# Softmax maxima on ScalarE's own queue, turned a slot earlier, and router logits in another bank

## What was changed

SyncE's `place_maxima` goes; `minus_max` on ScalarE waits for its own negation and issues one transfer for each half, and the semaphore counts 16 for each use instead of 32. SyncE reads the stacks of an item at the start of the next cycle. On TensorE the second half of the maxima is turned in slot 0 instead of slot 1, the projections move by half a slot or more, and the logits are formed in slot 4 in `misc[2]` instead of in slot 1 in `misc[0]`. ScalarE copies them in slot 5, where VectorE added the router's bias while copying in slot 2; the bias is added once to all logits in the routing. ScalarE's copy of the values moves from slot 5 to slot 4.

```diff
 # SyncE
-            def place_maxima(it, half):
-                eng.wait_ge(act_m, 2 * it + half + 1)
-                for c in range(2):
-                    at = TILE * c + ROWS
-                    eng.dma_start(q_stack[it % NSTK][at:at + 1, 4 * half:4 * half + 4, :].bitcast(F32),
-                                  m_neg[half][it % 2][4 * c:4 * c + 4, :].bitcast(F32)).then_inc(m_placed[half][it % 2], 16)
...
-                load, proj, smax, now = c + 5, c + 3, c + 1, c
-                if there(now):
-                    place_maxima(now, 1)
+                load, proj, stacks = c + 5, c + 3, c + 2
+                if there(stacks):
+                    eng.wait_ge(bounced[stacks % 2], 64 * (stacks // 2 + 1))
+                    wait(eng, pe_t, NPAIR * (stacks - NSTK + 1))
+                    read_stack(stacks, 0, q_stack, ((0, 0, 2), (2 * HD, 0, 1)))
+                    read_stack(stacks, 1, k_stack, ((0, 0, 1), (HD, 0, 2)))
...
-                if there(smax):
-                    place_maxima(smax, 0)
-                if there(proj):
-                    eng.wait_ge(bounced[proj % 2], 64 * (proj // 2 + 1))
-                    wait(eng, pe_t, NPAIR * (proj - NSTK + 1))
-                    read_stack(proj, 0, q_stack, ((0, 0, 2), (2 * HD, 0, 1)))
-                    read_stack(proj, 1, k_stack, ((0, 0, 1), (HD, 0, 2)))
 # ScalarE
             def minus_max(it, half):
                 eng.wait_ge(pe_mt, 2 * it + half + 1)
-                wait(eng, m_placed[half][it % 2], 32 * (it // 2))
+                wait(eng, m_placed[half][it % 2], 16 * (it // 2))
                 bk = misc[0] if half else misc[2]
                 a.activation(m_neg[half][it % 2][:, :], bk[0:H // 2, 0:S], ACT.Copy, scale=-1.0).then_inc(act_m, 1)
+                eng.wait_ge(act_m, 2 * it + half + 1)
+                a.dma_start(q_stack[it % NSTK][ROWS:P:TILE, 4 * half:4 * half + 4, :].bitcast(F32),
+                            m_neg[half][it % 2][:, :].bitcast(F32)).then_inc(m_placed[half][it % 2], 16)
...
-                    if p == 1 and there(now):
-                        minus_max(now, 1)
+                        # p == 0, behind the copy of x2t
+                        if there(now):
+                            minus_max(now, 1)
...
+                    if p == 4 and there(proj):
+                        # the copy into v_aug, until now in p == 5
...
                     if p == 5:
                         if there(smax):
                             minus_max(smax, 0)
+                        if there(norm - 1) and is_cross(norm - 1):
+                            it = norm - 1 - B
+                            eng.wait_ge(pe_lg, it + 1)
+                            a.activation(tables.lg[:, it * ST:(it + 1) * ST, :].rearrange("p t e -> p (t e)"),
+                                         misc[2][:, S:S + ST * E], ACT.Copy).then_inc(act_lg, 1)
 # VectorE
-                    if p == 2 and there(norm - 1) and is_cross(norm - 1):
-                        it = norm - 1 - B
-                        eng.wait_ge(pe_lg, it + 1)
-                        wait(eng, act_m, 2 * done(now))
-                        v.tensor_tensor(tables.lg[:, it * ST:(it + 1) * ST, :],
-                                        misc[0][:, S:S + ST * E].rearrange("p (t e) -> p t e", e=E),
-                                        rb_row[:, :].unsqueeze(1).to_broadcast([P, ST, E]), ALU.add).then_inc(dve_lg, 1)
 # TensorE, slot by slot after the change
 #   0: values(fin, 3); wait dve_ct(proj), act_v(proj - 1); max_rows(now, 1); project q, first half
 #   1: project q, second half; wait dve_ct, act_x2t; project k, first half
 #   2: project k, second half; wait act_m(now); project_values, first half
 #   3: values(now, 0); project_values, second half
 #   4: values(now, 1); wait dve_q, dve_y; logits of norm - 1 into misc[2]; max_rows(smax, 0)
 #   5: turn x of turn; wait act_m, act_lg, dve_q, act_ot, pool_ot; output(fin, 0)
 # before: max_rows(now, 1) and the logits in 1, project k in 2, project_values in 3 and 4
...
                         if there(fin):
                             wait(eng, act_m, min(2 * done(now) + 1, 2 * ITEMS))
+                            wait(eng, act_lg, done_cross(norm - 1))
                             wait(eng, dve_q, done(proj))
 # routing, VectorE
+            then(v.tensor_tensor(lg[:, :, :], lg[:, :, :], tables.rb_row[:, :].unsqueeze(1).to_broadcast(wide), ALU.add))
```

More of the change, by code:

```diff
@@ L111, in attention_program @@
         rw_sb = sb("rw_sb", [P, DC, E])
-        rb_row = sb("rb_row", [P, E])
         ident = tables.ident
@@ L193, in attention_program @@
         pool_res, pool_eps, pool_rstd, pool_z = sem("pool_res"), sem("pool_eps"), sem("pool_rstd"), sem("pool_z")
-        pe_x2t, pe_lg, act_x2t, dve_lg = sem("pe_x2t"), sem("pe_lg"), sem("act_x2t"), sem("dve_lg")
+        pe_x2t, pe_lg, act_x2t, act_lg = sem("pe_x2t"), sem("pe_lg"), sem("act_x2t"), sem("act_lg")
         tables_chain = sem("tables_chain")
@@ L272, in _ @@
             eng.dma_start(rw_sb[:, :, :], router[0].rearrange("(c p) e -> p c e", p=P)).then_inc(ld_rows, 16)
-            eng.dma_start(rb_row[:, :], router[1].partition_broadcast(P)).then_inc(ld_rows, 16)
+            eng.dma_start(tables.rb_row[:, :], router[1].partition_broadcast(P)).then_inc(ld_rows, 16)
             for c in CYCLES:
-                load, proj, smax, now = c + 5, c + 3, c + 1, c
-                if there(now):
-                    place_maxima(now, 1)
+                load, proj, stacks = c + 5, c + 3, c + 2
[4 more added lines that the diff above has]
+                    read_stack(stacks, 1, k_stack, ((0, 0, 1), (HD, 0, 2)))
                 if there(load) and load > 0:
@@ L495, in _ @@
                         high_part(proj, "k", 1, pe_k, act_k)
+                    if p == 4 and there(proj):
+                        eng.wait_ge(v_ones, NSTK)
+                        eng.wait_ge(pe_v, done(proj))
+                        wait(eng, pe_av, G * (proj - NSTK + 1))
+                        a.activation(v_aug[proj % NSTK][:, :, :, 0:HD].rearrange("p t h d -> p (t h) d"),
+                                     misc[0][:, :].rearrange("p (k d) -> p k d", d=HD), ACT.Copy).then_inc(act_v, 1)
                     if p == 5:
@@ L705, in weights @@
                 if p % 4 == 0:
-                    eng.wait_ge(m_placed[p // 4][it % 2], 32 * (it // 2 + 1))
+                    eng.wait_ge(m_placed[p // 4][it % 2], 16 * (it // 2 + 1))
                 wait(eng, act_exp, NPAIR * it + p)
@@ L810, in _ @@
                             values(fin, G - 1)
+                        if there(now):
+                            wait(eng, dve_ct, done_cross(proj))
+                            wait(eng, act_v, done(proj - 1))
+                            max_rows(now, 1)
                         if there(proj):
@@ L818, in _ @@
                             project(proj, "q", 2, 0, pe_q)
-                    if p == 1:
+                    if p == 1 and there(proj):
+                        project(proj, "q", 2, 1, pe_q)
+                        if proj in (0, B):
+                            eng.wait_ge(w_split, 2 if proj == 0 else 8)
                         wait(eng, dve_ct, done_cross(proj))
-                        wait(eng, act_v, done(proj - 1))
+                        wait(eng, act_x2t, done_cross(norm - 1))
+                        project(proj, "k", 1, 0, pe_k)
+                    if p == 2 and there(proj):
+                        project(proj, "k", 1, 1, pe_k)
+                        if proj == 0:
+                            eng.wait_ge(w_split, 3)
+                        wait(eng, act_m, 2 * done(now))
+                        wait(eng, act_v, done(proj - 1))
+                        if c == -2:
+                            eng.wait_ge(row_made, 2)
+                        project_values(proj, 0)
+                    if p == 3:
+                        if there(now):
+                            values(now, 0)
+                        if there(proj):
+                            project_values(proj, 1)
+                    if p == 4:
+                        if there(now):
+                            values(now, 1)
+                        wait(eng, dve_q, done(proj))
+                        wait(eng, dve_y, done(fin - 1))
                         if there(norm - 1) and is_cross(norm - 1):
@@ L825, in _ @@
                             for t in range(ST):
-                                dst = misc[0][:, S + t * E:S + (t + 1) * E]
+                                dst = misc[2][:, S + t * E:S + (t + 1) * E]
                                 for i in range(DC):
@@ L830, in _ @@
                             last.then_inc(pe_lg, 1)
[L831 to L858, removed]
                         if there(smax):
-                            wait(eng, dve_q, done(proj))
-                            wait(eng, dve_y, done(fin - 1))
                             max_rows(smax, 0)
@@ L903, in __init__ @@
```

(1 more changed line is left out.)

## What the kernel has to compute

```python
def _attn(q_in, k_in, v_in, wq, bq, wk, bk, wv, bv, wo, bo, causal):
    Q = (q_in @ wq + bq).reshape(Bq, Sq, H, HD)
    Kp = (k_in @ wk + bk).reshape(Bq, Sk, H, HD)
    V = (v_in @ wv + bv).reshape(Bq, Sk, H, HD)
    scores = jnp.einsum('bqhd,bkhd->bhqk', Q, Kp) / jnp.sqrt(jnp.float32(HD))
    if causal:
        scores = jnp.where(mask, scores, -jnp.inf)
    a = jax.nn.softmax(scores, axis=-1)
    o = jnp.einsum('bhqk,bkhd->bqhd', a, V).reshape(Bq, Sq, Dm)
    return o @ wo + bo
...
x = _layernorm(x + _attn(x, x, x, ..., True), ln1_g, ln1_b)
x = _layernorm(x + _attn(x, encoder_output, encoder_output, ..., False), ln2_g, ln2_b)
router_weights = jax.nn.softmax(xf @ rw + rb, axis=-1)   # in _moe: top 2 of 8 experts
x = _layernorm(x + _moe(x, router_w, router_b, ...), ln3_g, ln3_b)
```

## Where the time went without the edit

| | before |
|---|---|
| median of 3 runs | 1375.23 us (1370.65 to 1376.49) |
| the profiled execution: its own time, its span | 1373.69 us, 1371.7 us |
| TensorE busy, whole span | 1167.9 us (85%) |
| VectorE, ScalarE, GpSimd busy, whole span | 993.3, 842.3, 619.4 us |
| TensorE, VectorE, ScalarE busy in 40 to 730 us | 611.8, 511.7, 348.1 of 690 us |
| DMA engines' share, q1 (hardware) | 60.6% |

### One profiled run, no edit

One profiled execution on the slowest core, in us unless ns is written; L12 is line 12 of the kernel. 1 busy time (PEld: TensorE's weight loads), 2 busy tenths in 40 slices (PEclk: granted clock), 3 DMA queues, 4 the chain that ended last, 5 costly groups with the idle time before them and its releaser, 6 DMA issues. The chain is left out here.

```text
span 1371.7 us, 32449 instructions
## 1 busy us (share of the span) xinstructions
PE 1167.9 (85%) x11271; PEld 987.9 (72%) x11271; DVE 993.3 (72%) x1764; ACT 842.3 (61%) x1660; POOL 619.4 (45%) x865
## 2 busy tenths in 40 slices
PE   4498998889989899899987227999999999999965
PEld 3376776767766666666654126999999999999933
DVE  1356776867768788888874396888888888788636
ACT  2144454444546565565554026999999999899735
POOL 3003535445353444535435353555555554454348
PEclk9679999999999999999988557999999999999978
DMA  5886877868778787787730038677677777677265
GB/s 121 169 155 133 162 143 147 161 141 170 151 157 165 167 160 161 160 163 165 136 78 17 18 123 278 226 231 227 228 233 238 241 237 238 209 231 228 88 201 183
DMA packets 170372, 234.50 MB, mean 171 GB/s; under 512 B 20640, under 2 KB 130720, under 8 KB 170272
## 3 DMA queue, kind: packets, MB, share of 16 engines
q1 hardware_dynamic: 159136, 204.29, 60.6%
q0 software_dynamic: 10048, 28.85, 6.4%
q10 hardware_dynamic: 1088, 0.00, 0.0%
HBM read 175.98 MB, written 56.39 MB: 169 GB/s over the span
## 5 line engine op out<-in xcount | busy, mean ns | idle before, releaser
L442 ACT ACTIVATE probs<-t_bank 128x768 f32<-128x768 f32 (+1 forms) x256 | 235.1, 918 | 322.5 <-PE t_bank L723 190.6
L1410 DVE TENSOR_TENSOR wl<-w_raw,wh 128x512 fp32r<-128x512 f32 x312 | 215.2, 691 | 23.7 <-ACT wh L1376 2.7
L542 DVE TENSOR_REDUCE maxima<-s_bank 128x6 f32<-128x768 f32 x128 | 122.1, 954 | 113.1 <-PE s_bank L696 112.0
L1376 ACT ACTIVATE wh<-w_raw 128x512 fp32r<-128x512 f32 x312 | 198.9, 639 | 6.6 <-PEq L971 6.6
L538 DVE TENSOR_REDUCE maxima<-s_bank 128x4 f32<-128x1024 f32 x128 | 156.3, 1221 | 57.1 <-PE s_bank L686 55.5
L387 POOL TENSOR_TENSOR ot_lo<-ot,ot_hi 128x256 fp32r<-128x256 f32 x64 | 45.5, 732 | 330.3 <-ACT ot_hi L493 330.3
L1452 PE MATMUL h_bank<-xh,wh 128*128 128x256 f32 x624 | 180.6, 289 | 1.5 <-DVE xl L1414 1.5
L1452 PE MATMUL h_bank<-xl,wh 128*128 128x256 f32 x624 | 177.3, 284 | 0.0
L1452 PE MATMUL h_bank<-xh,wl 128*128 128x256 f32 x624 | 176.8, 283 | 0.0
L1404 DVE TENSOR_TENSOR hl<-h,hh 128x256 fp32r<-128x256 f32 x312 | 132.9, 426 | 60.4 <-ACT h L1366 55.2
L1434 PE MATMUL y_bank<-wh,hl 128*128 128x256 f32 x624 | 175.9, 282 | 0.0
(11 more groups left out here) (269 smaller groups left out, 2898.3 us busy)
## 6 DMA issues: line engine op xcount, KB each, us to landing
w_raw<-in_L_xattn_e_w_dram SPq DMA_DIRECT2D x78, 1024.0 KB, 5.4
q_stack<-qk_bounce SPq DMA_DIRECT2D x64, 256.0 KB, 4.5
k_stack<-qk_bounce SPq DMA_DIRECT2D x64, 256.0 KB, 7.2
qk_bounce<-q_hi SPq DMA_DIRECT2D x32, 256.0 KB
qk_bounce<-q_lo SPq DMA_DIRECT2D x32, 256.0 KB
qk_bounce<-k_hi SPq DMA_DIRECT2D x32, 256.0 KB
qk_bounce<-k_lo SPq DMA_DIRECT2D x32, 256.0 KB
q_stack<-qk_bounce SPq DMA_DIRECT2D x64, 128.0 KB, 5.0
```

Of the source, the lines that this page charges most:

```text
L442: a.activation(probs[g % 2][:, 2 * (p % 2):2 * (p % 2) + 2].rearrange("p h a s -> p h (a s)")[:, :, 0:cols], t_bank[:, :].rearrange("p (h ...
L542: v.tensor_reduce(maxima3[s][:, :, half, :, i].rearrange("p q c -> p c q"), s_bank[:, :].rearrange("p (c n) -> p c n", c=2)[:, :, 0:3 * P] ...
L1376: a.activation(piece(wh[near.parity], j), piece(w_raw[near.parity], j), ACT.Copy).then_inc(act_w, 1)
L1410: v.tensor_tensor(piece(wl[near.parity], j), piece(w_raw[near.parity], j), piece(wh[near.parity], j).bitcast(F32), ALU.subtract).then_inc( ...
```

## A guess before measuring

The prediction took TensorE to bound the attention part, where the change acts. From 1375 us it took 38 us of waits and added 16 us for the logit copy, giving about 1353 us, range 1328 to 1374 us.

## On the chip

Run time went down by 2.5%.

The changed kernel takes 1338.13 us, the median of 4 runs (1335.22 to 1345.73), against 1374.34 us for the kernel before in the same comparison: a ratio of 0.9748, 95% interval 0.9706 to 0.979. That is 36 us less; 22 us less was forecast.

The account below looks back on a forecast made before the run.

Parts of the forecast that it names:

- the first term: Attention, TensorE's fourth and zeroth slots: some 38 of the 46 us of waits for the negated maxima would go.
- The second term: Slot 5 of cross cycles: output projection waits for the logit copy behind ScalarE's issue, about 1 us, 16 times, 16 us.
- The way to a slower end: Issue and negation wait on ScalarE, about 0.85 us, fall 64 times between exponentials TensorE needs: 54 us, ending near 1388 us.

## Looking back

### Why the prediction was right, and where it was not

The main cause of the measured win is the order of transfers: the second half of the maxima now goes out ahead of the key stack's reads (768 KB for each item). So it no longer makes TensorE stand in slot 4, nor run at half clock behind the longest of these stands. TensorE's wait for the maxima fell from 46.4 to 13.0 us, and self-attention lost 40.6 us. The proof is from two sides. With only the sending moved to ScalarE's queue the time was 1367.1 us; with one wait added to that kernel, so that the key reads stay behind the maxima, it was 1326.66 us. With SyncE's old queue and only the earlier turn (and the logits' new place) it was 1378.86 us, and 1346.57 us once the second half's transfers were issued between the query reads and the key reads.

The new queue has a share of its own, through the first half of the maxima. In the last of these runs both halves go by SyncE's queue; there self-attention took 326.9 us against 304.3 in the changed kernel, and the 20.5 us that TensorE still waited in slot 0 of items 2 to 15 were all for the first half.

Point by point:

- That TensorE bounds attention and that its largest removable wait is the one for the maxima was right. So were the direction and the range of 1328 to 1374 us; the forecast of 1353 us was 15 us too high. That it came so near is in part luck: 18.0 us of TensorE's busy time won by a higher clock and 15.0 us lost in the last three items were both left out of the sum, and they nearly cancel.
- The step that failed is the mechanism of the first term. It had the maxima late because they "also stand behind the stack reads" on SyncE's queue, so that an earlier turn and a transfer issued from ScalarE "directly behind the negation" would take some 38 of the 46 us away. A queue of their own does not take them past the reads. With only the sending moved to ScalarE's queue the kernel gained 0.4% (ratio 0.9958, 0.9929 to 0.9987) and 37.6 us of the wait stayed: the maxima are issued at once, but in most cycles their packets move 5 to 7 us later, behind those reads. With the earlier turn on the old queue (and the logits' new place) nothing was gained (1.0046, 0.9999 to 1.0092): in the cycle looked at, the finished maxima sit for 4.3 us until SyncE has issued the key reads. In self-attention the two gave 13.4 and 5.8 us, and both together 40.6. Together they put the maxima ahead of the key reads, where the packets move 1.0 to 3.5 us after the issue. The Trainium skill, "Trainium Kernel Development and Optimization", Key Constraints, states that transfers issued from several engines all run on the same 16 DMA engines and interleave, and that issuing from several saves only the issue time; the 0.4% of the queue alone agrees, but no interleaving brought the small transfer ahead of the reads in those cycles.
- The first term's size was off as well. The waits gave back 33.4 us, less than 38, but the term left out the clock. In one cycle of the kernel before, the granted clock was 0.50 for 5.5 us behind a stall of 3.33 us, and in items 1 to 15 TensorE's busy time fell by 18.0 us (291.64 to 273.64) beside 19.7 us of waits.
- The second term, 16 us for the logits' copy behind the issue, was about right in its effect: with the copy ahead of the negation the kernel took 13.6 us less than the changed one, 1324.57 us. Its parts were not. The wait itself grew by 9.3 us (12.4 to 21.7), in items 16 to 28 from a mean of 0.6 to 1.2 us, so that 0.6 us came on top each time and not 1 us. And the 0.29 and 0.52 us from which it started are no range: they are the waits of one matmul and of its own weight load.
- Not foreseen: the last three items, in which nothing is left to project, took 66.9 instead of 51.9 us, cycle 30 at a clock of 0.71 instead of 0.91. Copying the logits first gets back 5.6 of these 15 us. The new order of work on TensorE seems to have a part in it, as the runs with the old order took 52.8 and 57.0 us there and those with the new one 57.7 to 66.9; that was not isolated and stays open.
- The way to a slower end, that 64 issues on ScalarE would hold up the exponentials, did not come about. With only the sending changed all 64 are there, and the kernel was not slower: TensorE's waits for exponentials in cross-attention were 5.0 us in all, against 3.7 before. With the key reads held besides, items 16 to 28 of cross-attention took 265.1 instead of 276.3 us. The 1388 us named for that end also do not follow from its terms: 1375 + 54 - 38 makes 1391.

### What to carry to other kernels

A small transfer that an engine waits for has to be issued ahead of the bulk transfers, not merely from a queue of its own: look at what is issued in the microseconds before it and hold back the bulk that has slack. Where two parts of a change each look like a gain, test each alone; here neither was worth more than 0.4%, and one wait of SyncE on top of the new queue was worth more than the whole change (1326.66 against 1338.13 us). A stall of TensorE costs more than its length when the clock falls behind it, so compare busy time and granted clock as well as waits.

### What the runs showed of the hardware

An 8 KB transfer on ScalarE's queue moved its packets 5.0 to 7.0 us after its issue in 11 of 14 cycles, and 2.0 to 5.0 us in the others, when SyncE had begun to issue an item's key reads before it, behind its query reads (768 KB each). It was 1.0 to 3.5 us in all 28 cycles of two kernels in which the transfer went out before the key reads, with none, some or nearly all of the query reads ahead of it; nearly all were ahead in the one that took longest. Whether it stood on the DMA engines or ahead of them, these runs do not tell.

The matmul work of items 1 to 15 cost 291.64 us with the stalls and 273.64 us without, at mean granted clocks of 0.94 and 0.99.
